# x1 turned in 32x32 blocks on VectorE and joined through DRAM, layer 3 one step later

## The chip, the cores and the metric

The kernel runs on one core of one Trainium2 chip. The metric is device time in microseconds. The kernel before takes 2611.45 us (median of 3 runs, 2611.25 to 2612.71).

## What is computed

128 graphs of 128 nodes with 512 features each go through two residual blocks. The first block holds a graph attention network of two layers, the second one a single layer; in the kernel these are layers 1, 2 and 3. Cut to what matters:

```python
# block 1: layer 1 has 4 heads of 256 features, layer 2 one head of 512
h  = elu(gat(x, mask_with_diagonal, W1, a_src1, a_dst1) + b1)
x1 = layernorm(x + gat(h, mask_with_diagonal, W2, a_src2, a_dst2) + b2)
# block 2: layer 3, one head of 512, mask without the diagonal
Wh  = x1 @ W3
e   = leaky(Wh @ a1 [:, None] + Wh @ a2 [None, :]);  e[adj == 0] = -9e15
att = softmax(e, axis=1)                    # over the node axis that the mask leaves
out = layernorm(x1 + leaky(att @ Wh))
```

A matmul contracts over the partitions, so `x1 @ W3` needs `x1` with its features on the partitions: the transposed `x1`.

## The kernel before

All weights stay in SBUF. Every fp32 operand of a matmul is split in a high and a low half (`*_hi`, made by ScalarE as a rounded copy, and `*_lo`, the rest, made by VectorE or GpSimd), and a product is three matmuls: hi*hi, hi*lo, lo*hi. The columns of a weight carry the attention vectors too, so one product gives the features and the two score terms of each node.

The work is a software pipeline over the graphs. Each engine runs a list of its own, `step(i)`, for i from 0 to 131 (`STEPS = B + 4`), written out by hand; the order within an engine is the order of the calls, and semaphores count graphs across engines. In step i layer 1's product works on graph i (`xw1`), the rest of layer 1 and layer 2's product on graph i-1 (`pt1`, `av1`, `ht`, `hw2`), layer 2's attention on graph i-2 (`pt2`, `av2`), layer 3's product on graph i-3 (`x1t`, `xw3`) and layer 3's attention, the last norm and the store on graph i-4 (`av3`, `residual3`, `normalise3`, `store_res`).

The score terms must lie along the free axis too. VectorE turns 32 columns (`att_xl`, `att_h`, `att_wh`, L722, L774, L834), SyncE writes them to DRAM (`columns1/2/3`) and reads them back to all partitions (`back1/2/3`), and GpSimd adds the mask (`scores1/2/3`, L974, L928, L948: `z1`, `z2`, `z3`). ScalarE makes `e` and `p` of them, VectorE the maxima (`negative_max`, L736). All DMAs are on SyncE's one queue, in the order of its list.

`x1` of a graph is made by ScalarE at the end of a step (`normalise2`, L650). In the next step TensorE transposes it in four 128x128 blocks into the PSUM bank `score` (`x1t`, L451), between the first and the second piece of `xw1`; ScalarE and VectorE make the halves from PSUM (`x1_halves`, L605; `x1_rest`, L826), and `xw3` follows after `av1`. `score` is shared with `pt1` and `av2`. The three banks `wide` are shared by `xw1` and `xw3`: `xw3` waits for `xl` of the step's own graph, which VectorE reads out of them (`bias_xl`, L728). `hw2` starts when the first halves of `ht` are made (`ht_rest`, L765).

Of the kernel before, what the change touches and what calls it, by code (L numbers as in the profile page):

```python
# [36 lines left out]
def resnorm_gat_kernel(nc, x, x_t, adj_t, w1, a_src1, a_dst1, b1, w2, a_src2, a_dst2, b2, w3, a3, out):  # L37
# [15 lines left out]
    RING = 5  # L53
    STEPS = B + 4

    with ExitStack() as ctx:
# [3 lines left out]
        def sem(name):  # L60
# [35 lines left out]
        y2, x1 = sb("y2", [P, D]), sb("x1", [P, 2, D])  # L96
# [14 lines left out]

        wide = ctx.enter_context(nc.psum_tensor("wide", [P, 3, 512], F32))
# [11 lines left out]
            for n in ("col1_out", "col2_out", "col3_out", "rows1_in", "rows2_in", "rows3_in"))  # L124

# [7 lines left out]
        (hw2_s, pt2_s, av2_s, x1t_s) = map(sem, ("hw2_s", "pt2_s", "av2_s", "x1t_s"))  # L133
# [19 lines left out]
        def live(g):  # L153
            return not isinstance(g, int) or 0 <= g < B
# [21 lines left out]
        a2_rows, a3_rows = res, x1  # L176
# [32 lines left out]
        def _(sp):  # L209
# [82 lines left out]

            def step(i, r):
                columns2(i - 2, r - 2)
                back2(i - 2, r - 2)
                load_adj(i + 2, r + 2)
                load_xt(i + 2, r + 2)
                columns1(i, r)
                back1(i, r)
                load_x(i, r)  # L300
                if is_step(i, 0):
                    load_part(PARTS3[1])
                columns3(i - 3, r - 3)
                back3(i - 3, r - 3)
                store_res(i - 4, r - 4)
# [23 lines left out]
        def _(pe):  # L329
# [11 lines left out]
            def xw1(g, r, kts):  # L341
# [4 lines left out]
                if kts[0] == 0:  # L346
# [5 lines left out]
                    wait(pe, wh_lo_s, g - 4)  # L352
# [10 lines left out]
            def pt1(g):  # L363

                if live(g):
                    wait(pe, p1_n_s, g)
                    wait(pe, x1_lo_s, g - 2)
# [40 lines left out]
            def hw2(g, kts):  # L408
# [3 lines left out]
                if kts[0] == 0:  # L412
# [3 lines left out]
                    wait(pe, lr3_s, g - 3)  # L416
# [28 lines left out]
            def x1t(g, r):  # L445

                c = r % 2
                if live(g):
                    wait(pe, x1_s, g)
                    for k in range(KT3):  # L450
                        mm = pe.transpose(score[:, k * P:(k + 1) * P], x1[:, c, k * P:(k + 1) * P],  # L451
                                          ident[:, :])
                    mm.then_inc(x1t_s, 1)

            def xw3(g, kts):
# [3 lines left out]
                if kts[0] == 0:  # L459
# [4 lines left out]
                    if before_end(g + 3):  # L464
                        wait(pe, xl_s, g + 3)
# [9 lines left out]
            def av3(g):  # L475

                if live(g):
# [4 lines left out]
                    if before_end(g + 2):  # L482
                        wait(pe, x2_lo_s, g + 2)
                    av_wide(pair[:, 0, :], p3_hi, p3_lo, wh_hi, wh_lo, av3_s)

            def step(i, r):
                xw1(i, r, [0])
                x1t(i - 3, r - 3)
                xw1(i, r, [1, 2])
                pt1(i - 1)  # L490
                xw1(i, r, [3])
                av3(i - 4)
                av1(i - 1)
                xw3(i - 3, [0, 1, 2])
                ht(i - 1, 0)
                xw3(i - 3, [3])
# [9 lines left out]
        def _(act):  # L506
# [94 lines left out]
            def x1_halves(g):  # L601
                if live(g):
                    wait(act, x1t_s, g)
                    wait(act, xw3_s, g - 1)
                    act.activation(x1_hi[:, :], score[:, :], ACT.Copy).then_inc(x1_hi_s, 1)  # L605
# [40 lines left out]
            def normalise2(g, r):  # L646
                if live(g):
                    wait(act, nmr2_s, g)
                    wait(act, y3_s, g - 2)
                    act.activation(x1[:, r % 2, :], y2[:, :], ACT.Identity, bias=ln2[:, 14:15],  # L650
# [10 lines left out]
            def step(i, r):  # L661
                x2_halves(i - 2)
                x1_halves(i - 3)
                xt_halves(i + 1, r + 1)
                leaky3(i - 4)
                exp3(i - 4)
                p3_halves(i - 4)
# [3 lines left out]
                leaky_out3(i - 4)  # L671
# [5 lines left out]
                root_guess(i - 4, ln3, mv3_s, lnv3_s, guess3_s)  # L677
# [3 lines left out]
                wh_halves(i - 3)  # L681
                normalise3(i - 4, r - 4)
# [18 lines left out]
        def _(dve):  # L701
# [120 lines left out]
            def x1_rest(g):  # L822
                if live(g):
                    wait(dve, x1_hi_s, g)
                    wait(dve, xw3_s, g - 1)
                    dve.tensor_tensor(x1_lo[:, :], score[:, :], x1_hi[:, :], ALU.subtract).then_inc(x1_lo_s, 1)  # L826
# [23 lines left out]
            def step(i, r):  # L850
                att_h(i - 2, r - 2)
                denominator(i - 1, den1, rden1, p1_s, H, p1_n_s, rden1_s)
                x2_rest(i - 2)
                x1_rest(i - 3)
# [184 lines left out]
```

## Time and profile before

| | |
|---|---|
| median of the timed runs | 2611.45 us |
| the profiled execution | 2608.03 us |
| its span, first to last instruction | 2606.2 us |
| TensorE busy | 2488.2 us (95%) |
| VectorE busy | 1850.8 us (71%) |
| ScalarE busy | 1874.7 us (72%) |
| GpSimd busy | 1352.7 us (52%) |
| granted TensorE clock, mean | 0.989 |
| DMA, queue of SyncE | 167.97 MB, 20.7% of 16 engines' time |

The page names five engines: PE is TensorE (PEld its weight loads), DVE VectorE, ACT ScalarE, POOL GpSimd, SP SyncE, which issues the DMAs. Busy shares are over the whole span. L336 is the line of the helper for all split products, so a product is told by its tiles: `wide<-w_hi,xt_hi` is `xw1`, `pair<-w_hi,ht_hi` is `hw2`, `wide<-w_hi,x_hi` is `xw3`. In a row of idle time, what stands behind the arrow is what ended it.

### The profile page before, as it was taken

What the parts mean: (1) busy time and instruction counts of PE and PEld (TensorE: products, weight loads), DVE (VectorE), ACT (ScalarE), POOL (GpSimd) and SP (SyncE); (2) the same over time, 40 slices, a digit from 0 to 9 for tenths busy, and PEclk for the clock granted to TensorE, in tenths of its full rate; (3) what the DMA queues carried; (4) which work ended last, traced back from release to release, by engine and by line L of the source; (5) the groups of instructions that cost most, each with busy time, mean ns of one, the idle gap of its engine ahead of it and who ended that gap; (6) DMA issues with size and microseconds to landing.
All of it is one profiled execution on the core that took longest, in us unless ns stands there. A gap on an engine that the chain in (4) does not pass through costs nothing.

```text
span 2606.2 us, 58767 instructions
## 1 busy us (share of the span) xinstructions
PE 2488.2 (95%) x18304; PEld 2417.4 (93%) x18304; DVE 1850.8 (71%) x4724; ACT 1874.7 (72%) x4750; POOL 1352.7 (52%) x1302
## 2 busy tenths in 40 slices
PE   2899999999999999999999999999999999999995
PEld 2899999999999999999999999999999999999994
DVE  7577777777777777777776776777777776776774
ACT  2577777777777777777777777777777777777774
POOL 6455555555555555555555555555555555555551
PEclk8999999999999999999999999999999999999997
DMA  4122122222222122221222122221222122122110
GB/s 153 45 68 64 63 71 62 63 71 61 63 71 62 63 71 62 63 72 61 63 71 63 62 72 61 63 71 62 63 69 64 63 72 61 63 71 62 63 62 22
DMA packets 138693, 171.73 MB, mean 66 GB/s; under 512 B 20752, under 2 KB 69904, under 8 KB 138384
## 3 DMA queue, kind: packets, MB, share of 16 engines
q1 hardware_dynamic: 138384, 167.97, 20.7%
q8 instruction: 149, 2.44, 0.4%
q14 instruction: 160, 1.31, 0.2%
HBM read 133.96 MB, written 33.95 MB: 64 GB/s over the span
## 4 chain that ended last, share of the span: by engine, by line
issue 35%; PE 33%; POOL 22%; ACT 5%; DVE 4%; DMA 1%; POOLq 0%; SPq 0%; DVEq 0%; ACTq 0%
PE wide L336 14%; PE pair L336 11%; POOL xl_lo L982 7%; POOL p_n L921 3%; POOL x_b L934 3%; POOL y L967 2%; POOL mask L955 2%; PE heads L389 2%; ACT lr L637 2%; POOL z L928 2%; POOL z L948 1%; POOL mask L959 1%; DVE ht_lo L765 1%; PE score L432 1%; PE pair L432 1%
## 5 line engine op out<-in xcount | busy, mean ns | idle before, releaser
L336 PE MATMUL pair<-w_hi,ht_hi 128*128 128x258 f32 x2048 | 422.6, 288 | 35.3 <-DVE ht_lo L765 35.3
L336 PE MATMUL pair<-w_lo,ht_hi 128*128 128x258 f32 x2048 | 414.9, 284 | 0.0
L336 PE MATMUL pair<-w_hi,ht_lo 128*128 128x258 f32 x2048 | 414.4, 283 | 0.0
L336 PEld LDWEIGHTS pair<-w_hi,ht_hi 128*128 128x128 f32 x2048 | 325.2, 189 | 73.5 <-issue 62.1
L982 POOL TENSOR_TENSOR xl_lo<-xl,xl_hi 128x1024 fp32r<-128x1024 f32 x128 | 304.8, 2381 | 159.1 <-ACT xl_hi L532 159.1
L336 PE MATMUL wide<-w_hi,xt_hi 128*128 128x344 f32 x1536 | 348.1, 335 | 40.0 <-POOL w_lo L915 28.7
L336 PE MATMUL wide<-w_lo,xt_hi 128*128 128x344 f32 x1536 | 327.7, 322 | 0.0
L336 PE MATMUL wide<-w_hi,xt_lo 128*128 128x344 f32 x1536 | 325.4, 320 | 0.0
L336 PEld LDWEIGHTS pair<-w_hi,ht_lo 128*128 128x128 f32 x2048 | 320.0, 191 | 0.0
L336 PEld LDWEIGHTS pair<-w_lo,ht_hi 128*128 128x128 f32 x2048 | 317.8, 190 | 0.0
L967 POOL TENSOR_TENSOR y<-lr,x 128x512 f32<-128x512 f32 x128 | 164.7, 1287 | 253.5 <-ACT lr L637 253.5
L921 POOL TENSOR_TENSOR p_n<-p,rden 128x512 f32<-128x512 f32 x128 | 133.4, 1042 | 312.1 <-DVE rden L742 312.1
L336 PEld LDWEIGHTS wide<-w_hi,xt_hi 128*128 128x128 f32 x1536 | 243.2, 190 | 40.2 <-issue 40.2
L336 PEld LDWEIGHTS wide<-w_hi,xt_lo 128*128 128x128 f32 x1536 | 260.1, 189 | 0.0
L336 PEld LDWEIGHTS wide<-w_lo,xt_hi 128*128 128x128 f32 x1536 | 258.3, 189 | 0.0
L942 POOL TENSOR_TENSOR xt_lo<-xt,xt_hi 128x512 fp32r<-128x512 f32 x128 | 165.5, 1293 | 134.0 <-ACT xt_hi L526 133.9
L757 DVE SCALAR_TENSOR_TENSOR h<-ex,heads 128x512 f32<-128x512 f32 x256 | 175.9, 688 | 67.6 <-ACT ex L564 67.3
L336 PE MATMUL wide<-w_hi,x_hi 128*128 128x258 f32 x1024 | 220.3, 297 | 0.4 <-DVE xl L728 0.4
L571 ACT ACTIVATE ht_hi<-heads 128x512 fp32r<-128x512 f32 x256 | 153.6, 600 | 81.4 <-PE heads L405 81.1
L540 ACT ACTIVATE e<-z,att 128x128 f32<-128x128 f32 x512 | 164.1, 391 | 65.3 <-POOL z L974 65.2
L974 POOL TENSOR_TENSOR z<-rows,mask 128x512 f32<-128x512 f32 x128 | 150.5, 1175 | 114.0 <-DMA rows<-att_d 114.0
L336 PE MATMUL wide<-w_lo,x_hi 128*128 128x258 f32 x1024 | 209.6, 286 | 0.0
(113 smaller groups left out, 6402.6 us busy)
## 6 DMA issues: line engine op xcount, KB each, us to landing
xt<-in_x_t SPq DMA_DIRECT2D x128, 256.0 KB, 3.2
rows<-att_d SPq DMA_DIRECT2D x128, 256.0 KB, 3.4
x_in<-in_x SPq DMA_DIRECT2D x128, 256.0 KB, 3.6
out<-res SPq DMA_DIRECT2D x128, 256.0 KB, 3.1
rows<-att_d SPq DMA_DIRECT2D x256, 64.0 KB, 3.1
adj<-in_adj_t SPq DMA_DIRECT2D x128, 64.0 KB, 3.1
att_d<-att1t SPq DMA_DIRECT2D x512, 0.5 KB
w_raw<-in_w SPq DMA_DIRECT2D x9, 512.0 KB, 3.7
```

Source lines behind the costliest of these rows:

```text
L336: mm = pe.matmul(d, lhs[a], rhs[b](ch), start=(k == 0 and n == 0), stop=(k == kts - 1 and n == 2), skip_group_check=True)
L389: pe.matmul(heads[:, half, (k % 2) * F:(k % 2 + 1) * F], p1_hi[:, k, :], v[:, k * F:(k + 1) * F], start=(k % 2 == 0 and n == 0), stop=Fals ...
L432: mm = pe.matmul(dst, a[:, :], b[:, :, :].rearrange("p a b -> p (a b)")[:, 0:D], start=(n == 0), stop=(n == 2), skip_group_check=True)
L540: last = act.activation(e1[:, k, :], z1[:, k, :], ACT.Prelu, bias=att1[:, H + k:H + k + 1], alpha=SLOPE)
L571: act.activation(ht_hi[:, half * 512:(half + 1) * 512], heads[:, half, :], ACT.Copy, bias=-1.0).then_inc(ht_hi_s, 1)
L757: dve.scalar_tensor_tensor(out=h[:, cols], in0=ex[:, cols], scalar=1.0, in1=heads[:, b, :], op0=ALU.min, op1=ALU.max).then_inc(h_s, 1)
L921: pool.tensor_tensor(p1_n[:, :, :], p1[:, :, :], rden1[:, :].unsqueeze(2).broadcast_to([P, H, N]), ALU.mult).then_inc(p1_n_s, 1)
L934: pool.tensor_tensor(x_b2[:, r % 2, :], x_in[:, r % 2, :], b2_rows[:, :], ALU.add).then_inc(x_b2_s, 1)
L942: pool.tensor_tensor(xt_lo[:, c, :], xt[:, c, :], xt_hi[:, c, :], ALU.subtract).then_inc(xt_lo_s, 1)
L967: pool.tensor_tensor(y3[:, :], lr3[:, :], x1[:, r % 2, :], ALU.add).then_inc(y3_s, 1)
L974: pool.tensor_tensor(z1[:, :, :], rows1[:, :, :], mask0[:, r % RING, :].unsqueeze(1).broadcast_to([P, H, N]), ALU.add).then_inc(z1_s, 1)
L982: pool.tensor_tensor(xl_lo[:, :], xl[:, 0:HF], xl_hi[:, :], ALU.subtract).then_inc(xl_lo_s, 1)
```

## The change

Three things. First, `x1` is no longer transposed by TensorE. VectorE turns each 32x32 block of it in place (`turn_x1`), SyncE writes the turned blocks to DRAM (`blocks_out`, one store of 256 KB) and reads them back in four loads (`blocks_back`), one for each 32 partitions, that put the blocks in their places; each piece of such a load is a run of 32 floats, 128 bytes. The result is the transposed `x1` in SBUF (`x1_t`). Second, its halves are made from SBUF: `x1_halves` by ScalarE late in the step, `x1_rest` by GpSimd instead of VectorE. Third, as this way is longer, layer 3 moves back by one step: its product works on graph i-4, its attention on graph i-5, `newton` and `normalise3` of layer 3 go to the front of step i for graph i-6, and the store of that graph stands ahead of `columns1`. The rings of masks and of `x1` get one more buffer, and the waits that name a distance in graphs are set to the new one. STEPS becomes B + 6.

```diff
-    RING = 5
-    STEPS = B + 4
+    RING = 6
+    STEPS = B + 6
...
-        y2, x1 = sb("y2", [P, D]), sb("x1", [P, 2, D])
+        y2, x1 = sb("y2", [P, D]), sb("x1", [P, 3, D])
+        x1_blocks, x1_t = sb("x1_blocks", [P, D]), sb("x1_t", [P, D])
...
+        x1_d = nc.dram_tensor("x1_d", (2, N, D), F32, kind="Internal").ap()
...
+            def blocks_out(g, r):
+                c = r % 2
+                if live(g):
+                    wait(sp, x1b_s, g)
+                    wait_dma(sp, x1t_in, g - 2, c, 4)
+                    sp.dma_start(x1_d[c], x1_blocks[:, :]).then_inc(x1_out[c], 16)
+
+            def blocks_back(g, r):
+                c = r % 2
+                if live(g):
+                    wait_dma(sp, x1_out, g, c)
+                    wait(sp, x1_hi_s, g - 1)
+                    wait(sp, x1_lo_s, g - 1)
+                    for q in range(4):
+                        sp.dma_start(
+                            x1_t[32 * q:32 * q + 32, :].rearrange("i (k b j) -> i k b j", k=KT3, b=4),
+                            x1_d[c].rearrange("(b i) (k q j) -> q i k b j", b=4, k=KT3, q=4)[q]).then_inc(x1t_in[c], 16)
+
             def step(i, r):
+                blocks_out(i - 3, r - 3)
                 columns2(i - 2, r - 2)
                 back2(i - 2, r - 2)
+                blocks_back(i - 3, r - 3)
                 load_adj(i + 2, r + 2)
                 load_xt(i + 2, r + 2)
+                store_res(i - 6, r - 6)
                 columns1(i, r)
                 back1(i, r)
                 load_x(i, r)
                 if is_step(i, 0):
                     load_part(PARTS3[1])
-                columns3(i - 3, r - 3)
-                back3(i - 3, r - 3)
-                store_res(i - 4, r - 4)
+                columns3(i - 4, r - 4)
+                back3(i - 4, r - 4)
...
-                    wait(pe, wh_lo_s, g - 4)
+                    wait(pe, wh_lo_s, g - 5)
...
-                    wait(pe, x1_lo_s, g - 2)
+                    wait(pe, y2_s, g - 2)
...
-                    wait(pe, lr3_s, g - 3)
+                    wait(pe, lr3_s, g - 4)
...
-            def x1t(g, r):
-
-                c = r % 2
-                if live(g):
-                    wait(pe, x1_s, g)
-                    for k in range(KT3):
-                        mm = pe.transpose(score[:, k * P:(k + 1) * P], x1[:, c, k * P:(k + 1) * P],
-                                          ident[:, :])
-                    mm.then_inc(x1t_s, 1)
...
-                    if before_end(g + 3):
-                        wait(pe, xl_s, g + 3)
+                    if before_end(g + 4):
+                        wait(pe, xl_s, g + 4)
...
-                    if before_end(g + 2):
-                        wait(pe, x2_lo_s, g + 2)
+                    if before_end(g + 3):
+                        wait(pe, x2_lo_s, g + 3)
...
             def step(i, r):
-                xw1(i, r, [0])
-                x1t(i - 3, r - 3)
-                xw1(i, r, [1, 2])
+                xw1(i, r, [0, 1, 2])
                 pt1(i - 1)
                 xw1(i, r, [3])
-                av3(i - 4)
+                av3(i - 5)
                 av1(i - 1)
-                xw3(i - 3, [0, 1, 2])
+                xw3(i - 4, [0, 1, 2])
                 ht(i - 1, 0)
-                xw3(i - 3, [3])
+                xw3(i - 4, [3])
                 pt2(i - 2)
                 ht(i - 1, 1)
...
-            def x1_halves(g):
-                if live(g):
-                    wait(act, x1t_s, g)
+            def x1_halves(g, r):
+                if live(g):
+                    wait_dma(act, x1t_in, g, r, 4)
                     wait(act, xw3_s, g - 1)
-                    act.activation(x1_hi[:, :], score[:, :], ACT.Copy).then_inc(x1_hi_s, 1)
+                    act.activation(x1_hi[:, :], x1_t[:, :], ACT.Copy).then_inc(x1_hi_s, 1)
...
                     wait(act, nmr2_s, g)
-                    wait(act, y3_s, g - 2)
-                    act.activation(x1[:, r % 2, :], y2[:, :], ACT.Identity, bias=ln2[:, 14:15],
+                    wait(act, y3_s, g - 3)
+                    wait(act, x1b_s, g - 3)
+                    act.activation(x1[:, r % 3, :], y2[:, :], ACT.Identity, bias=ln2[:, 14:15],
                                    scale=ln2[:, 13:14]).then_inc(x1_s, 1)
...
             def step(i, r):
                 x2_halves(i - 2)
-                x1_halves(i - 3)
                 xt_halves(i + 1, r + 1)
-                leaky3(i - 4)
-                exp3(i - 4)
-                p3_halves(i - 4)
+                leaky3(i - 5)
+                normalise3(i - 6, r - 6)
+                exp3(i - 5)
+                p3_halves(i - 5)
                 p1_halves(i - 1)
                 leaky2(i - 2)
                 exp2(i - 2)
-                leaky_out3(i - 4)
+                leaky_out3(i - 5)
                 elu_exp(i - 1, 0)
                 elu_exp(i - 1, 1)
                 if is_step(i, 0):
                     attention_hi(PARTS2)
                 xl_halves(i)
-                root_guess(i - 4, ln3, mv3_s, lnv3_s, guess3_s)
+                root_guess(i - 5, ln3, mv3_s, lnv3_s, guess3_s)
                 ht_halves(i - 1, 0)
                 p2_halves(i - 2)
                 ht_halves(i - 1, 1)
-                wh_halves(i - 3)
-                normalise3(i - 4, r - 4)
+                wh_halves(i - 4)
+                x1_halves(i - 3, r - 3)
...
-            def x1_rest(g):
-                if live(g):
-                    wait(dve, x1_hi_s, g)
-                    wait(dve, xw3_s, g - 1)
-                    dve.tensor_tensor(x1_lo[:, :], score[:, :], x1_hi[:, :], ALU.subtract).then_inc(x1_lo_s, 1)
+            def turn_x1(g, r):
+                if live(g):
+                    wait(dve, x1_s, g)
+                    wait_dma(dve, x1_out, g - 1, r - 1)
+                    dve.transpose(x1_blocks[:, :], x1[:, r % 3, :]).then_inc(x1b_s, 1)
...
             def step(i, r):
+                turn_x1(i - 3, r - 3)
                 att_h(i - 2, r - 2)
                 denominator(i - 1, den1, rden1, p1_s, H, p1_n_s, rden1_s)
                 x2_rest(i - 2)
-                x1_rest(i - 3)
-                negative_max(i - 4, e3[:, :], nmax3[:, :], e3_s, nmax3_s, p3_s, 1)
-                denominator(i - 4, den3, rden3, p3_s, 1, p3_lo_s, rden3_s)
-                p3_rest(i - 4)
+                newton(i - 6, ln3, guess3_s, step3_s, factor3_s, rstd3_s, nmr3_s, res_s)
+                negative_max(i - 5, e3[:, :], nmax3[:, :], e3_s, nmax3_s, p3_s, 1)
+                denominator(i - 5, den3, rden3, p3_s, 1, p3_lo_s, rden3_s)
+                p3_rest(i - 5)
                 p1_rest(i - 1)
                 negative_max(i - 2, e2[:, :], nmax2[:, :], e2_s, nmax2_s, p2_s, 1)
                 att_xl(i, r)
                 bias_xl(i)
                 denominator(i - 2, den2, rden2, p2_s, 1, y2_s, rden2_s)
                 elu(i - 1, 0)
-                statistics(i - 4, ln3, y3, y3_s, bn3_s, mv3_s)
+                statistics(i - 5, ln3, y3, y3_s, bn3_s, mv3_s)
                 elu(i - 1, 1)
                 if is_step(i, 0):
                     attention_columns(PARTS2[3:], vectors2_in)
@@ -869,12 +883,11 @@
                     attention_columns(PARTS3[:1], vectors3_in)
                 if is_step(i, 1):
                     attention_columns(PARTS3[1:], vectors3_in)
-                newton(i - 4, ln3, guess3_s, step3_s, factor3_s, rstd3_s, nmr3_s, res_s)
                 ht_rest(i - 1, 0)
                 p2_rest(i - 2)
-                att_wh(i - 3, r - 3)
+                att_wh(i - 4, r - 4)
                 ht_rest(i - 1, 1)
-                wh_rest(i - 3)
+                wh_rest(i - 4)
                 residual2(i - 2, r - 2)
...
-                    pool.tensor_tensor(y3[:, :], lr3[:, :], x1[:, r % 2, :], ALU.add).then_inc(y3_s, 1)
+                    pool.tensor_tensor(y3[:, :], lr3[:, :], x1[:, r % 3, :], ALU.add).then_inc(y3_s, 1)
...
+            def x1_rest(g):
+                if live(g):
+                    wait(pool, x1_hi_s, g)
+                    wait(pool, xw3_s, g - 1)
+                    pool.tensor_tensor(x1_lo[:, :], x1_t[:, :], x1_hi[:, :], ALU.subtract).then_inc(x1_lo_s, 1)
...
-                residual3(i - 4, r - 4)
+                residual3(i - 5, r - 5)
...
-                scores3(i - 3, r - 3)
+                x1_rest(i - 3)
+                scores3(i - 4, r - 4)
```

## Rows read from the trace of the kernel before

**Rows 1.** The page, busy time, share of the span and instructions of each engine.

```profile
PE 2488.2 (95%) x18304; PEld 2417.4 (93%) x18304; DVE 1850.8 (71%) x4724; ACT 1874.7 (72%) x4750; POOL 1352.7 (52%) x1302
```

**Rows 2.** Waits: engine, line, releaser; us in total, times, longest us.

```profile
POOL z L948 <- DMA rows<-att_d: 226.2, 128, 9.3
...
PE pair L336 <- DVE ht_lo L765: 35.3, 128, 4.6
...
POOL z L928 <- DMA rows<-att_d: 12.0, 8, 5.6
```

**Rows 3.** Timeline of PE, one step: start, duration, line, tiles, count, idle before.

```profile
1311.39 0.63 PE L336 MATMUL wide<-w_hi,xt_hi 128*128 128x344 f32 x3
...
1312.33 0.63 PE L336 MATMUL wide<-w_hi,xt_lo 128*128 128x344 f32 x3
1312.80 0.60 PE L451 MATMUL score<-ident,x 128*128 128x128 f32 x4
...
1313.71 0.63 PE L336 MATMUL wide<-w_lo,xt_hi 128*128 128x344 f32 x3
...
1320.07 0.41 PE L336 MATMUL wide<-w_hi,x_hi 128*128 128x258 f32 x2
...
1324.37 0.48 PE L336 MATMUL pair<-w_hi,ht_hi 128*128 128x258 f32 x2 [0.23 <-DVE ht_lo L765]
...
1330.92 0.63 PE L336 MATMUL wide<-w_hi,xt_hi 128*128 128x344 f32 x3
```

**Rows 4.** Timeline of ACT in that step.

```profile
1310.68 0.82 ACT L650 ACTIVATE x<-y,ln 128x512 f32<-128x512 f32 x1
...
1317.62 0.40 ACT L585 ACTIVATE e<-z,att 128x128 f32<-128x128 f32 x1 [0.32 <-POOL z L928]
...
1326.40 1.28 ACT L540 ACTIVATE e<-z,att 128x128 f32<-128x128 f32 x4 [0.44 <-POOL z L974]
```

**Rows 5.** Timeline of DVE in that step.

```profile
1311.66 0.20 DVE L774 STREAM_TRANSPOSE att2t<-pair 128x32 f32<-128x32 f32 x1
...
1318.46 1.19 DVE L728 TENSOR_TENSOR xl<-wide,b_rows 128x1032 f32<-128x1032 f32 x1
...
1328.47 0.69 DVE L736 TENSOR_REDUCE nmax<-e 128x4 f32<-128x512 f32 x1
```

**Rows 6.** Timeline of SP in that step: DMA issues and the time that SP spends on them.

```profile
1311.90 0.50 SPq L268 DMA_DIRECT2D att_d<-att2t  x1
1313.47 0.31 SPq L276 DMA_DIRECT2D rows<-att_d  x1
...
1318.57 2.08 SPq L252 DMA_DIRECT2D att_d<-att1t  x4
...
1326.57 0.42 SPq L244 DMA_DIRECT2D out<-res  x1
```

**Rows 7.** Timeline of SP at the end of the span.

```profile
2563.69 0.31 SPq L276 DMA_DIRECT2D rows<-att_d  x1
```

**Rows 8.** Timeline of POOL at the end of the span.

```profile
2566.51 0.43 POOL L928 TENSOR_TENSOR z<-rows,mask 128x128 f32<-128x128 f32 x1 [5.57 <-DMA rows<-att_d]
```

**Rows 9.** Timeline of POOL in the step of rows 3.

```profile
1317.11 0.48 POOL L928 TENSOR_TENSOR z<-rows,mask 128x128 f32<-128x128 f32 x1
...
1325.20 1.17 POOL L974 TENSOR_TENSOR z<-rows,mask 128x512 f32<-128x512 f32 x1 [0.84 <-DMA rows<-att_d]
```

**Rows 10.** The page, groups of instructions: POOL's subtraction over 512 columns in SBUF.

```profile
L942 POOL TENSOR_TENSOR xt_lo<-xt,xt_hi 128x512 fp32r<-128x512 f32 x128 | 165.5, 1293 | 134.0 <-ACT xt_hi L526 133.9
```

**Rows 11.** Windows: busy us of PE, PEld, DVE, ACT, POOL; PEclk, DMA share, GB/s.

```profile
1316.00:1317.00 1.00, 1.00 (x10) 0.98 (x9) 0.65 (x1) 0.61 (x2) 1.00 (x1) 1.00 0.75 270
...
1319.00:1320.00 1.00, 1.00 (x11) 1.00 (x10) 0.72 (x2) 0.88 (x2) 0.50 (x1) 1.00 0.01 1
```

**Rows 12.** Timeline of PE at the end of the span: layer 3's attention, two rounds.

```profile
2582.94 0.76 PE L432 MATMUL pair<-wh_hi,p_hi 128*128 128x512 f32 x1 [3.20 <-ACT p_hi L631]
...
2596.62 0.77 PE L432 MATMUL pair<-wh_hi,p_hi 128*128 128x512 f32 x1 [7.73 <-DVE p_lo L847]
```

More of the change, by code:

```diff
@@ L124, in resnorm_gat_kernel @@
             for n in ("col1_out", "col2_out", "col3_out", "rows1_in", "rows2_in", "rows3_in"))
+        x1_out, x1t_in = ([sem(f"{n}_{c}") for c in range(2)] for n in ("x1_out", "x1t_in"))
         ident_zero, ident_made, consts_made = sem("ident_zero"), sem("ident_made"), sem("consts_made")
@@ L132, in resnorm_gat_kernel @@
         (xw1_s, pt1_s, av1_s, ht_s) = map(sem, ("xw1_s", "pt1_s", "av1_s", "ht_s"))
-        (hw2_s, pt2_s, av2_s, x1t_s) = map(sem, ("hw2_s", "pt2_s", "av2_s", "x1t_s"))
+        (hw2_s, pt2_s, av2_s, x1b_s) = map(sem, ("hw2_s", "pt2_s", "av2_s", "x1b_s"))
         (xw3_s, av3_s) = map(sem, ("xw3_s", "av3_s"))
@@ L175, in resnorm_gat_kernel @@
         a1_rows = (h, ex)
-        a2_rows, a3_rows = res, x1
+        a2_rows, a3_rows = res, x1[:, 0:2, :]
         scratch = (y3, lr3, y2)
```

## Prediction

> **What bounds the kernel now.** I read the page first: TensorE is busy for 95% of the span [rows 1]. That alone does not say that its work is the bound, so the waits come next: in 128 graphs TensorE loses 35.3 us to `ht_lo`, 0.28 us a step, and otherwise only at the two ends [rows 2]. Then TensorE's timeline of one step in the middle: it runs from 1311.39 to 1330.92, 19.53 us, without a hole but one of 0.23 us ahead of `hw2` [rows 3]. So a step is as long as TensorE's list, as long as everything that it waits for keeps coming early enough. How early was the last thing to read: the timelines of ScalarE, VectorE, SyncE and GpSimd over that step. Below, t counts from 1311.39, the start of `xw1`.
>
> **What TensorE saves.** The four transposes of `x1` stand between the first and the second piece of `xw1`. Groups of three matmuls follow each other after 0.47 us (1312.33 to 1312.80); over the transposes the next two groups begin 1.38 us after the one ahead (1312.33 to 1313.71) where 2 x 0.47 = 0.94 would do [rows 3]. The transposes cost 0.44 us a step, their own time and the slower group behind them. In the 124 steps that hold all three layers this is 54.6 us.
>
> **What is put ahead of the other waits.** `turn_x1` is now first in VectorE's step. It needs `x1`, which ScalarE ends at 1310.68 + 0.82 = 1311.50, t = 0.11 [rows 4], so it can start at 0.15. No row shows a turn of 512 columns. From below: a reduction over 512 columns in SBUF takes 0.69 us; from above: sixteen turns of 32 columns at 0.20 us, 3.2 us [rows 5]. The turn is one instruction, so I take 0.72 us, the first row and a little more: 0.15 to 0.87. `att_h` stood here at 0.20 and its turned columns ended at 0.27 + 0.20 = 0.47 [rows 5]; now they end near 1.08.
>
> SyncE has a new first item too. `blocks_out` waits for the turn, so it is issued at 0.91 and takes 0.42 us as the store of `res` does, also 256 KB out; `columns2`, queued behind it, goes out at 1.39 where it stood at 0.51. That, not the 1.08, is what counts. `back2` came 1.57 us after `columns2` [rows 6]; I add 0.05 us for the 256 KB in the DMA queues ahead of four runs of 128 bytes: 3.01. With nothing else to hold it, GpSimd's `z2` starts 2.82 us after `back2`'s issue (2563.69 to 2566.51 in the last step) [rows 7, 8]. So `z2` runs from 5.83 to 6.31. Before it ran from 5.72 to 6.20, and its rows had mostly lain ready (12.0 us of waiting in eight steps [rows 2, 9]). Its own `x_b2` ahead of it is no longer last, as `xt_hi` loses `x1_hi` in front of it. `leaky2` started at 6.23 behind `z2`, after 0.32 us of idleness [rows 4]; now at 6.34. All that ScalarE and VectorE have in order behind it moves by +0.11: `nmax2`, the columns of `att1`, `xl` (ends at 7.07 + 1.19 = 8.26, now 8.37 [rows 5]).
>
> **What that leaves of the saving.** TensorE would reach `xw3` at 8.68 - 0.44 = 8.24. `xw3` overwrites the bank that `xl` reads, so it waits until about 8.41. The step gains 0.27 us, not 0.44. ScalarE's way to `hw2` gives a little more (0.33), so the wait for `xl` decides. 124 x 0.27 = 33.5 us.
>
> **What I cost at nothing.** The halves of `x1`: ScalarE reads SBUF instead of PSUM late in the step, in the place of `normalise3`. GpSimd gets `x1_rest`, 1.29 us like `xt_lo` [rows 10], in the 1.77 us a step (226.2 / 128) in which it waited for `rows3` [rows 2]; without that cover `z3`, and then `p1_n`, would be late by the rest. `newton3` and `normalise3` in front of the step take the place of `x1_rest` and `x1_halves` there, with the wait on TensorE gone. The two ring sizes and the later wait indices bind nothing.
>
> **The DMAs.** `blocks_out` lands some 3.1 us after its issue (the load of `rows2`, a quarter of its bytes, needed 2.82), at 4.0. Four `blocks_back` at 0.5 us of issue each (as one of the four of `columns1`, 2.08 / 4 [rows 6]) bring SyncE to 6.0, `adj`, `xt` and now `res` to 7.45; `columns1` stood at 7.18 and its columns come at 7.30, so 7.5. They bring 2048 packets of 128 bytes, 128 on each of 16 DMA engines. The one row with such packets alone shows a share of 0.01 for 1 GB/s, some 8 packets in a microsecond: 0.16 us of engine time, with the rounding 10 to 30 ns each [rows 11]. I take 20 ns: 2.6 us for each engine. If the engines take one queue's transfers in order, they start behind `rows2`, at about 5.85, and end at 8.45; `adj`, `xt` and `res` behind them, 576 KB, take 2.1 us at the 270 GB/s of the busiest row [rows 11], 10.55. The last packets of `columns1` are due at about 10.4, so they lose 0.15. `z1`, which came 6.63 us after `columns1` (1318.57 to 1325.20 [rows 6, 9]), comes at 14.1 to 14.3 instead of 13.8. Before, `e1` ended at 1326.40 + 1.28 = 1327.68 and `nmax1`, which needs it, began 0.79 us later, at 1328.47 [rows 4, 5]; 0.27 of these go with the shorter step, so `z1` may come until some 14.3. That leaves nearly nothing, the thinnest place of the change.
>
> By the Trainium skill ("DMA: Bandwidth & Descriptors", section Specifications), a transfer wants runs of at least 512 bytes, and below that the engine reads, modifies and writes. If that doubled a packet's time here it would be rival 1 with 40 ns, priced there; the row above is of stores to DRAM and shows no such doubling, but these runs end in SBUF, which no row shows.
>
> **The two ends.** Layer 3 comes a step later, so the end has one more round of it. A round there, from `av3` to `av3`, is 2596.62 - 2582.94 = 13.7 us [rows 12]; the turn and `blocks_out` ahead of `columns2` add some 0.9 us in the last-but-one round: +14.6. Nothing hides it: TensorE is idle there. The start of the pipeline gains perhaps 1 us, which I leave out.
>
> **Sum.** 2606.2 - 33.5 + 14.6 = 2587.3 us of span; 1.8 us lie around the span (2608.03 against 2606.2), so 2589.1. The median of the timed runs is 2611.45, 3.4 above the profiled execution; the same change of -18.9 gives **2592.5**. Its own range: no saving left on the steps 2626, all 0.44 us kept 2571.5.
>
> **Rivals.**
> 1. *Slower: the packets hold up `columns1`.* All DMAs are on SyncE's queue; if its transfers go in order, `columns1`, and with it `rows1`, `z1`, the scores and `x1`, waits behind the 128-byte packets. It decides from about 22 ns a packet. At 30 ns the store ends at 5.85 + 3.84 + 2.1 = 11.8, 1.4 late, 0.2 of it covered: 1.2 - 0.27 = +0.93 us a step, 2611 + 14.6 + 115 = 2741. At 40 ns, 2.5 - 0.27 = 2.2 us a step: 2900. Four issues of 0.8 us instead of 0.5 would do much the same as 30 ns. For it: the queue was empty at this time before, and now 256 KB in 128-byte runs and a store stand in it. Against it: the one row of such packets. Chance 0.25.
> 2. *The turn, or the way through DRAM behind it, is longer.* A turn of 1.2 us (twice a column's time) or a `columns2` held by 0.4 us makes +0.11 into +0.5: 2626 + 124 x 0.15 = 2645; half of it, 2620. (The far end of 3.2 us would be +2.2 us a step, 2900; I give it no more than 0.02 of the chance.) For it: no row has either. Against it: 0.20 us for 32 columns leaves little room for more than a column's time each. Chance 0.22.
> 3. *The whole saving is kept,* as `z2` and `xl` come no later: 2571.5. For it: `leaky2` has 0.3 us of idleness ahead of it. Against it: `blocks_out` stands ahead of `columns2` in SyncE's order, whatever it costs. Chance 0.08.
>
> **How the numbers follow.** The forecast has 0.45. Timing of this kernel can tell about 0.2%, 5 us, from no change. Faster: 0.40 of the forecast's 0.45, and rival 3: 0.48. Within 0.2%: 0.05 of the forecast, 0.05 of rival 2, 0.02 of rival 1: 0.12. Slower: the rest, 0.40. The range goes from rival 3, 2570, to 2665, which takes in rival 2 and the mild part of rival 1; some 0.15 of rival 1 lies above.
>
> **What would show it.** Right: no transposes of `x1` on TensorE, steps of 19.2 to 19.3 us, a new wait of `xw3` for `xl` of under 0.2 us a step, `z2` starting right after its rows and no longer after `x_b2`, a turn of about 0.7 us, and one round more at the end. Wrong: `z1` after 14.3, a step above 19.4 us, `nmax1` waiting for `e1`, issues of `blocks_back` above 0.7 us each, or packets of 128 bytes above 22 ns.

## The result, and the profile after

The changed kernel takes 2667.93 us (median of 4 runs, 2659.84 to 2675.16) against 2611.77 before: ratio 1.0214, 95% interval 1.0183 to 1.0244. It is slower, as the whole interval lies above 1; 2592.5 was forecast, with a range of 2570 to 2665. The profiled execution took 2670.09 us, its span is 2668.3 (2606.2 before), 62.1 us more. By the starts of `xw1` in the trace, these are +43.3 us in the 123 steps that hold all three layers (19.89 us a step in the mean, 19.54 before; -33.5 us was forecast), +17.0 from the start of the last `xw1` to the end (100.0 against 83.0; +14.6 was forecast) and +1.8 at the start. The granted TensorE clock is 1.00 over these steps in both traces, its level of 2.4 GHz, so it has no part in the difference.

TensorE, from the page (busy us, share, instructions), and from the chain of waits (us in total, times, longest):

```profile
PE 2468.5 (93%) x17792; PEld 2372.6 (89%) x17792; DVE 1743.9 (65%) x4724; ACT 1826.4 (68%) x4750; POOL 1508.6 (57%) x1430
```
```profile
POOL z L987 <- DMA rows<-att_d: 271.7, 127, 4.1
ACT e L552 <- POOL z L987: 217.7, 126, 4.2
POOL z L941 <- DMA rows<-att_d: 167.9, 128, 7.3
PE wide L360 <- DVE xl L741: 51.9, 107, 1.6
DVE nmax L749 <- ACT e L552: 39.0, 58, 2.4
PE pair L360 <- DVE ht_lo L778: 36.8, 128, 5.6
```

512 matmul instructions are gone, and TensorE's share has fallen too. `ht_lo` costs what it did [rows 2]. New is the wait of `xw3` (`wide`) for `xl`, in 107 of 128 graphs. The first and the third line say where it comes from: GpSimd waits longer for the rows of the scores of layer 1 (L987, 114.0 us before), and now in every step for those of layer 2 (L941), for which it had waited in eight steps only [rows 2]. Both end with the landing of a DMA, so the subtraction that GpSimd took over (`x1_rest`) is not what makes `z1` and `z2` late. `nmax1` waits for `e1` in 58 graphs (L749), which the prediction had among the signs of its being wrong.

In each of the 123 steps the next `xw1` starts 10.89 to 10.93 us after `xw3`, 10.92 in the mean (10.86 before). So what the steps lost, they lost ahead of `xw3`: 8.98 us into the step in the mean, 8.68 before.

One of the short steps, from 1311.14 to 1330.60, 19.46 us: TensorE's timeline (start, duration, instruction, idle time ahead), to be read beside [rows 3]; t counts from the start of `xw1`, as in the prediction.

```profile
1311.14 0.63 PE L360 MATMUL wide<-w_hi,xt_hi 128*128 128x344 f32 x3
...
1319.67 0.48 PE L360 MATMUL wide<-w_hi,x_hi 128*128 128x258 f32 x2
1319.99 0.41 PE L360 MATMUL wide<-w_lo,x_hi 128*128 128x258 f32 x2
...
1324.05 0.48 PE L360 MATMUL pair<-w_hi,ht_hi 128*128 128x258 f32 x2 [0.23 <-DVE ht_lo L778]
...
1330.60 0.63 PE L360 MATMUL wide<-w_hi,xt_hi 128*128 128x344 f32 x3
```

`xw3` starts at t = 8.53 (8.68 before); its second group follows after 0.32 us where later ones take 0.24. VectorE and SyncE in the same step, beside [rows 5, 6]:

```profile
1311.29 0.71 DVE L839 STREAM_TRANSPOSE x_blocks<-x 128x512 f32<-128x512 f32 x1 [0.88 <-ACT x L663]
...
1318.33 1.19 DVE L741 TENSOR_TENSOR xl<-wide,b_rows 128x1032 f32<-128x1032 f32 x1
```
```profile
1312.03 0.32 SPq L302 DMA_DIRECT2D x_d<-x_blocks  x1
1312.44 0.49 SPq L272 DMA_DIRECT2D att_d<-att2t  x1
1314.15 0.31 SPq L280 DMA_DIRECT2D rows<-att_d  x1
1314.57 2.66 SPq L311 DMA_DIRECT2D x_t<-x_d  x4
1317.27 0.62 SPq L242 DMA_DIRECT2D adj<-in_adj_t  x1
1317.99 0.38 SPq L230 DMA_DIRECT2D xt<-in_x_t  x1
1318.42 0.43 SPq L248 DMA_DIRECT2D out<-res  x1
1318.95 2.15 SPq L256 DMA_DIRECT2D att_d<-att1t  x4
```

The turn takes 0.71 us; `xl` ends at t = 8.38. The four `blocks_back` take 2.66 us of issue, and `columns1` goes out at 7.81, right behind the store of `res`: SyncE's list, no longer `att1t`, sets it. SyncE's waits for `att1t`, before and after:

```profile
SPq L252 <- DVE att1t L722: 481.2, 128, 9.2
```
```profile
SPq L256 <- DVE att1t L735: 16.2, 5, 9.4
```

This is a short step; 21 of the 123 are no longer than it. The median is 19.67 us, the best 19.39, and single ones reach 21.87. How a long one comes about is seen at 911.23 and in the step behind it, which begins at 930.69 and takes 21.53 us; SyncE, GpSimd, ScalarE, VectorE and TensorE in turn:

```profile
918.09 1.57 SPq L230 DMA_DIRECT2D xt<-in_x_t  x1
919.70 0.43 SPq L248 DMA_DIRECT2D out<-res  x1
920.23 2.39 SPq L256 DMA_DIRECT2D att_d<-att1t  x4
923.72 0.33 SPq L264 DMA_DIRECT2D rows<-att_d  x1
...
927.08 1.17 POOL L987 TENSOR_TENSOR z<-rows,mask 128x512 f32<-128x512 f32 x1 [3.17 <-DMA rows<-att_d]
...
928.27 1.28 ACT L552 ACTIVATE e<-z,att 128x128 f32<-128x128 f32 x4 [2.72 <-POOL z L987]
...
931.23 0.82 ACT L663 ACTIVATE x<-y,ln 128x512 f32<-128x512 f32 x1
...
932.08 0.71 DVE L839 STREAM_TRANSPOSE x_blocks<-x 128x512 f32<-128x512 f32 x1 [0.88 <-ACT x L663]
...
938.66 0.42 POOL L941 TENSOR_TENSOR z<-rows,mask 128x128 f32<-128x128 f32 x1 [1.93 <-DMA rows<-att_d]
...
941.30 0.48 PE L360 MATMUL wide<-w_hi,x_hi 128*128 128x258 f32 x2 [1.33 <-DVE xl L741]
```

One issue takes 1.57 us instead of 0.38. `columns1` goes out at t = 9.00, `z1` starts at 15.85, `e1` and `x1` end late, the turn of the next step starts at 1.39 instead of 0.15, `z2` at 7.97, `xw3` at 10.61. Before the change such issues cost little: of 24 above 1.0 us, 23 fell on the store of `res`, the last item of SyncE's step, and the longest of the 123 steps took 19.93 us.

### The profile page after: what moved, and what is told of

It reads as the page before. It is cut to its first block, busy times and chain, and to the rows that moved or that the text cites. A ratio compares the mean times of both kernels' runs of the same rounds, so it can differ in the third digit from the quotient of the medians.

```text
span 2668.3 us, 58887 instructions
## 1 busy us (share of the span) xinstructions
PE 2468.5 (93%) x17792; PEld 2372.6 (89%) x17792; DVE 1743.9 (65%) x4724; ACT 1826.4 (68%) x4750; POOL 1508.6 (57%) x1430
## 4 chain that ended last, share of the span: by engine, by line
issue 45%; POOL 33%; PE 10%; DVE 4%; ACT 4%; DMA 1%; POOLq 1%; SPq 0%; ACTq 0%; DVEq 0%
POOL xl_lo L1001 10%; POOL x_b L947 5%; PE wide L360 4%; POOL p_n L934 4%; POOL x_lo L995 4%; PE pair L360 3%; POOL y L980 3%; POOL mask L968 3%; POOL z L941 2%; POOL z L961 2%; ACT e L597 1%; ACT lr L649 1%; DVE nmax L749 1%; DVE y L724 1%; DMA rows<-att_d 1%
## 5 line engine op out<-in xcount | busy, mean ns | idle before, releaser
L360 PE MATMUL wide<-w_hi,xt_hi 128*128 128x344 f32 x1536 | 336.8, 327 | 40.8 <-POOL w_lo L928 28.4
L987 POOL TENSOR_TENSOR z<-rows,mask 128x512 f32<-128x512 f32 x128 | 149.5, 1168 | 271.7 <-DMA rows<-att_d 271.7
L360 PE MATMUL wide<-w_hi,x_hi 128*128 128x258 f32 x1024 | 229.2, 305 | 53.9 <-DVE xl L741 51.9
L778 DVE SCALAR_TENSOR_TENSOR ht_lo<-heads,ht_hi 128x512 fp32r<-128x512 f32 x256 | 176.9, 691 | 150.3 <-ACT ht_hi L583 150.2
L749 DVE TENSOR_REDUCE nmax<-e 128x1 f32<-128x128 f32 (+1 forms) x384 | 159.9, 417 | 118.2 <-ACT e L597 70.3
L360 PEld LDWEIGHTS wide<-w_hi,x_hi 128*128 128x128 f32 x1024 | 159.2, 192 | 76.2 <-issue 75.6
L562 ACT ACTIVATE p<-e,nmax 128x128 f32<-128x128 f32 x512 | 199.8, 391 | 30.4 <-DVE nmax L749 26.6
```

The source lines that it names most:

```text
L360: mm = pe.matmul(d, lhs[a], rhs[b](ch), start=(k == 0 and n == 0), stop=(k == kts - 1 and n == 2), skip_group_check=True)
L562: act.activation(p1[:, k, :], e1[:, k, :], ACT.Exp, bias=nmax1[:, k:k + 1], accum_out=den1[:, k:k + 1]).then_inc(p1_s, 1)
L749: dve.tensor_reduce(nmax, e, AX.X, ALU.max, negate=True).then_inc(nmax_s, 1)
L778: dve.scalar_tensor_tensor(out=ht_lo[:, cols], in0=heads[:, half, :], scalar=-1.0, in1=ht_hi[:, cols], op0=ALU.add, op1=ALU.subtract).then ...
L987: pool.tensor_tensor(z1[:, :, :], rows1[:, :, :], mask0[:, r % RING, :].unsqueeze(1).broadcast_to([P, H, N]), ALU.add).then_inc(z1_s, 1)
```

## The experiments

Theory 1: SyncE's issues ahead of `columns1` make it, `z1` and the next `x1` late. Theory 2: the 128-byte packets load the DMA engines. Theory 3: turn and `blocks_out` at the head of the step make `z2`, `xl` and `xw3` late.

**The shift of layer 3 alone** (`shift_only`), from the kernel before:

```
+x1_halves(i - 3, r - 3)           # at its old place, into x1_hi[:, r % 2, :]
-xw3(i - 3, [0, 1, 2])
+xw3(i - 4, r - 4, [0, 1, 2])
-av3(i - 4)
+av3(i - 5)
```

> The kernel before with layer 3 one step later and nothing else: TensorE still turns x1 with its four transposes, at their old place, into halves kept two deep, and no block goes through DRAM. If the shift costs the one round more at the end and nothing else: steps of 19.53 us as before, the stretch from the start of the last xw1 to the end 13.7 us longer, 2625 us (2622 to 2629). If the shift itself disturbs the steps (layer 3's DMAs and its work on ScalarE and VectorE fall on other places), a part of the 43 us that the steps lost is here too: 2640 to 2665.

2624.31 us, 1.0051 of before (1.0036 to 1.0066), mean step 19.54. The shift costs the longer end, 13 us by the medians (in its trace 98.2 us from the last `xw1` to the end, 83.0 before), and nothing in the steps. `newton`, `normalise3` and the store of layer 3 stand at their old places here, so this run does not test their move to the front of the step.

**TensorE's saving alone** (`no_turn`), from the kernel before:

```
-xw1(i, r, [0])
-x1t(i - 3, r - 3)
-xw1(i, r, [1, 2])
+xw1(i, r, [0, 1, 2])
 def x1_halves(g):
-    wait(act, x1t_s, g)
+    wait(act, x1_s, g)
```

> The kernel before with the four transposes of x1 left out and nothing put in their place: the halves of x1 are taken from what stands in the same bank, so layer 3 works on other numbers. It prices what TensorE can save at most by this change. If TensorE's list is the whole bound, a step falls from 19.53 to 19.09 us and the time to 2611 - 55 = 2556. If xw3 then waits for xl, which ends at 8.26, and starts slowly after that wait as it did in the changed kernel, a step is 19.25 to 19.35 and the time 2575 to 2588; that would put a good part of the saving that was missed on the old order around xl and not on the way through DRAM.

2555.57 us, 0.9792 (0.9774 to 0.9809). TensorE's timeline, one step:

```profile
1191.15 0.63 PE L336 MATMUL wide<-w_hi,xt_hi 128*128 128x344 f32 x3
...
1199.37 0.40 PE L336 MATMUL wide<-w_hi,x_hi 128*128 128x258 f32 x2
...
1203.66 0.48 PE L336 MATMUL pair<-w_hi,ht_hi 128*128 128x258 f32 x2 [0.24 <-DVE ht_lo L753]
...
1210.21 0.63 PE L336 MATMUL wide<-w_hi,xt_hi 128*128 128x344 f32 x3
```

19.06 us, without a wait for `xl`; `xw3` starts at 8.22. The whole 0.44 us can be had (mean step 19.11, 19.54 before). With the shift's 13 us the change could have come to 2568; the other 100 us of the changed kernel lie in the turn, the way through DRAM and what was moved for them.

**The loads behind back1** (`loads_late`), from the changed kernel:

```
-load_adj(i + 2, r + 2)
-load_xt(i + 2, r + 2)
-store_res(i - 6, r - 6)
 columns1(i, r)
 back1(i, r)
 load_x(i, r)
+load_adj(i + 2, r + 2)
+load_xt(i + 2, r + 2)
+store_res(i - 6, r - 6)
```

> The changed kernel with three items of SyncE's list moved: the loads of adj and xt and the store of res stand behind the load of x and no longer ahead of columns1. Theory 1, SyncE's issues ahead of columns1 make it late: columns1 goes out at 7.2 to 7.4 us of the step and no longer at 7.8 to 8.4, z1 starts at 14.0 to 14.3 (mean 15.26 in the changed kernel), mean steps of 19.5 to 19.55, 2620 to 2630 us. Theory 2, the 128-byte packets hold up the transfers behind them: columns1 is issued earlier, but its landing takes that much longer, z1 stays at 15 us and above in the mean, 2655 to 2670. Theory 3, the turn and the store of the blocks at the head of the step are what costs: z2 stays as late and irregular as it is, 2650 to 2668.

2682.27 us, 1.0272 (1.0255 to 1.0289): slower still, and outside all three ranges. `columns1` went out at 7.28 in an undelayed step, as theory 1 has it, yet `z1` came at 15.53 in the mean. The page's list of DMA issues (count, KB each, median us from issue to landing), changed kernel first:

```profile
rows<-att_d SPq DMA_DIRECT2D x128, 256.0 KB, 3.4
```
```profile
rows<-att_d SPq DMA_DIRECT2D x128, 256.0 KB, 4.4
```

`rows1` lands 1.0 us later, with 576 KB issued behind it that stood ahead of it in the changed kernel. None of the three theories had that.

**Plain rows** (`four_plain`, `one_plain`), from the changed kernel:

```
 for q in range(4):
-    sp.dma_start(x1_t[32*q:32*q + 32, :].rearrange(...), x1_d[c].rearrange(...)[q])
+    sp.dma_start(x1_t[32*q:32*q + 32, :], x1_d[c][32*q:32*q + 32, :])
```
```
-for q in range(4): ...
+sp.dma_start(x1_t[:, :], x1_d[c])
```

> The changed kernel with the four loads of the blocks as plain rows: the same 256 KB in four loads of 32 rows, but each row one run of 2 KB instead of sixteen of 128 bytes. The blocks are not put together, so layer 3 works on other numbers. Theory 1 (SyncE's issues): the four issues stay; with 0.6 us and more each columns1 stays late, 2655 to 2670; if a plain row's issue is as short as that of the store of res, 0.42, columns1 comes 0.9 us earlier and the time is 2625 to 2635. Theory 2 (packets): 2048 packets become 128, way through DRAM regular again, 2620 to 2635 whatever the issues take; the issue times tell the two apart. Theory 3 (head of the step): 2650 to 2668.

> The changed kernel with one load of 128 plain rows of 2 KB in the place of the four loads of 128-byte runs: neither the packets nor three of the four issues. The blocks are not put together, so layer 3 works on other numbers. Theories 1 and 2 both: columns1 at 7.2 to 7.3 us, z1 at 14.0 to 14.2, steps of 19.40 to 19.45, 2613 to 2622 us. Theory 3, the turn and the store of the blocks ahead of columns2 cost the step by themselves: mean steps of 19.6 and more, 2640 to 2660.

2648.14 us (1.0140, 1.0125 to 1.0155) and 2740.91 us (1.0494, 1.0474 to 1.0514). SyncE's timelines, the four loads and the one:

```profile
1347.77 1.76 SPq L311 DMA_DIRECT2D x_t<-x_d  x4
```
```profile
1386.55 0.31 SPq L280 DMA_DIRECT2D rows<-att_d  x1
1386.97 0.37 SPq L310 DMA_DIRECT2D x_t<-x_d  x1
```

Shorter issues, 0.44 us each, and 128 packets for 2048 bring `columns1` to 7.57 in the mean (8.38) and make `z1` 1.0 us earlier, worth 20 us; with issues this short, theory 1 had 2625 to 2635. The single load has no short runs and one issue, and is the slowest of all, far above every range: with 256 KB at once behind `back2`, `z2` comes at 6.82 in the mean (6.33 in the changed kernel), 3.7 us after `back2` (2.9). The turn starts at 0.15 there, so none of this comes from a late `x1`. Theory 2 keeps at most the 20 us of `four_plain`, which it shares with the shorter issues; what counts more is how much is issued right behind a load that the scores wait for.

**The store of res back at the end** (`store_end`) and **a new order** (`reordered`, `reordered_sync_only`), from the changed kernel:

```
 load_xt(i + 2, r + 2)
-store_res(i - 6, r - 6)
 columns1(i, r)
 ...
 back3(i - 4, r - 4)
+store_res(i - 6, r - 6)
```
```
 # SyncE's list, both
-blocks_out, columns2, back2, blocks_back, adj, xt, res, columns1, back1, x, columns3, back3
+columns2, blocks_out, back2, adj, xt, blocks_back, columns1, back1, x, columns3, back3, res
 # VectorE, reordered only
-turn_x1(i - 3, r - 3)
 att_h(i - 2, r - 2)
 denominator(i - 1, ...)
+turn_x1(i - 3, r - 3)
```

> The changed kernel with the store of res alone moved back to the end of SyncE's list: one issue of 0.43 us less ahead of columns1. Theory 1 (SyncE's issues ahead of columns1 make it late): columns1 at 7.3 to 7.4 us, no longer SyncE-bound in most steps, z1 at 14.1 to 14.5, the lateness that comes with z1 gone; what is left is the lateness of z2: mean steps of 19.55 to 19.65, 2632 to 2645. If the bytes on the engines count and not the issues: the same 256 KB are moved elsewhere in the step, behind back3, and z3 is late instead; 2655 to 2668.

> The changed kernel with two orders changed. On VectorE the turn stands behind att_h and the denominators of layer 1. On SyncE the list is columns2, blocks_out, back2, adj, xt, blocks_back, columns1, back1, x, columns3, back3, and the store of res at the end. So columns2 goes out at 0.51 us as before the change, the store of the blocks fills the wait for its landing, back2 goes out at 2.1, and 0.9 us of other issues stand between it and the blocks' loads. If the places in these two lists cost the time and neither the packets nor the bytes: z2 at 5.7 or earlier, columns1 at 7.2, xl no later than 8.26, z1 at 14.0, steps of 19.1 to 19.3 without scatter, 2570 to 2605 us: under the kernel before. If the 128-byte packets load the engines whatever the order is: z2 and z1 stay irregular, mean steps of 19.6 and more, 2640 to 2665.

> The changed kernel with SyncE's list alone in the order columns2, blocks_out, back2, adj, xt, blocks_back, columns1, back1, x, columns3, back3, store of res; on VectorE the turn stays first. Now columns2 goes out near 1.05 us, back2 at 2.65, z2 comes at 5.5 to 5.8. If SyncE's order is the whole loss, this is as good as the kernel with VectorE's order changed too, within 5 us. If the turn ahead of att_h costs by itself, 0.1 to 0.3 us a step more than that kernel: 12 to 37 us.

2641.92 (1.0121, 1.0105 to 1.0137), 2618.67 (1.0033, 1.0021 to 1.0045) and 2639.09 us (1.0111, 1.0095 to 1.0127). One issue of 0.43 us less ahead of `columns1` is worth 26 us, as theory 1 said, though `columns1` came at 7.72 in the mean and not at 7.3 to 7.4. The turn's place is worth another 20, as theory 3 said: behind `att_h`, `columns2` is back at 0.51 and the store of the blocks fits into the wait for its landing. But `reordered` missed its 2605: `z2` starts 3.7 us after `back2` (2.9 in the changed kernel). `adj` and `xt` now stand right behind it, which the next runs test.

**What stands behind back2** (`little_back`, `back_apart`, `back_apart_x`, `xt_behind_back2`). All four have the turn behind `att_h`, as `reordered` has. The first cuts the blocks' loads of `reordered` to a sixteenth part; the others move lines of SyncE:

```
 # little_back
+sp.dma_start(x1_t[32*q:32*q + 32, 0:32], x1_d[c][32*q:32*q + 32, 0:32])
 # reordered
 columns2, blocks_out, back2, adj, xt, blocks_back, columns1, back1, x, columns3, back3, res
 # back_apart
 columns2, blocks_out, back2, blocks_back, adj, columns1, back1, x, columns3, xt, back3, res
 # back_apart_x
 columns2, blocks_out, back2, blocks_back, adj, columns1, back1, columns3, xt, back3, res, x
 # xt_behind_back2
 columns2, blocks_out, back2, xt, blocks_back, adj, columns1, back1, columns3, back3, res, x
```

> The reordered kernel with its four loads of the blocks cut to 32 of 512 columns of each row, so 16 KB in 128 packets where 256 KB in 2048 were loaded; the halves of x1 are taken from x1 itself and layer 3 works on other numbers. The four issues and the store of the blocks stay. It prices the bytes and packets of these loads. If they hold up rows2 and columns1: z2 at 5.3 to 5.5, steps of 19.1, 2570 to 2580. If the store of the blocks, adj and xt around back2 do it: 2600 to 2615.

> The reordered kernel (2619 us) with SyncE's list changed once more: columns2, blocks_out, back2, blocks_back, adj, columns1, back1, x, columns3, xt, back3, store of res. Now nothing is issued for 1.6 us behind back2, and 256 KB less ahead of columns1. Theory A, rows2 is late because what is issued right behind back2 shares the DMA engines with it: z2 starts 2.9 to 3.1 us after back2's issue, at 5.0 to 5.3, and no longer 3.7 after it; xl is early, xw3 waits for nothing, steps of 19.08 to 19.15, 2572 to 2585 us. Theory B, the loads of 128-byte runs hold up rows2 and rows1 wherever they stand: z2 stays near 5.9 and the time at 2610 to 2625.

> As the kernel with back2 left alone, with the load of x moved too, from behind back1 to the end of SyncE's list. By theory A rows1 then lands sooner as well: z1 starts 2.9 to 3.1 us after back1 and no longer 3.4, so at 13.2 to 13.5; as z1 is not last there, the time is the same as with x behind back1, within 4 us, unless z1 was still late in some steps: then up to 10 us less. By theory B no change of z1.

> The best kernel so far (2584 us) with one line moved: the load of xt, 256 KB, is issued right behind back2 and no longer between columns3 and back3. SyncE has 1.2 us of waiting at that place, so its issue of 0.43 us delays no other issue. If a transfer that is issued later slows one that was issued before it: z2 starts 3.5 to 3.8 us after back2's issue and no longer 3.2, xw3 waits for xl again, 2592 to 2610 us. If transfers of one queue pass in their order: z2 as it was, z3 earlier by what xt no longer takes, the time the same within 4 us.

`little_back` 2609.48 us (0.9998, 0.9989 to 1.0008): with the bytes and packets of the blocks' loads gone and 0.95 us of their issue with them (1.72 us for 2.67), but `adj` and `xt` behind `back2`, 9 us are won, and `z2` is still 3.65 us behind `back2`. `back_apart` 2587.04 (0.9912, 0.9897 to 0.9927), `back_apart_x` 2583.70 (0.9899, 0.9884 to 0.9913): both about 1% under the kernel before, their intervals below 1. Theory A holds in size, though the distance fell to 3.2 us, not to 3.1 or less, and the time of the first stayed 2 us above its range. In the second `z1` came 3.2 us after `back1` (3.4 in the first), at 13.9 in the mean, where 13.2 to 13.5 was expected. `xt_behind_back2` differs from `back_apart_x` by one line and takes 2612.09 us (1.0005, 0.9996 to 1.0014), 28 us more, a little above the range. SyncE, GpSimd and TensorE of these two, one step each, first `back_apart_x` (from 1290.02), then `xt_behind_back2` (from 1305.77):

```profile
1292.15 0.38 SPq L280 DMA_DIRECT2D rows<-att_d  x1
1293.74 2.66 SPq L311 DMA_DIRECT2D x_t<-x_d  x4
...
1295.51 0.43 POOL L941 TENSOR_TENSOR z<-rows,mask 128x128 f32<-128x128 f32 x1 [0.80 <-DMA rows<-att_d]
...
1298.28 0.41 PE L360 MATMUL wide<-w_hi,x_hi 128*128 128x258 f32 x2
```
```profile
1307.91 0.38 SPq L280 DMA_DIRECT2D rows<-att_d  x1
1308.39 0.40 SPq L230 DMA_DIRECT2D xt<-in_x_t  x1
1309.51 2.68 SPq L311 DMA_DIRECT2D x_t<-x_d  x4
...
1311.51 0.43 POOL L941 TENSOR_TENSOR z<-rows,mask 128x128 f32<-128x128 f32 x1 [1.03 <-DMA rows<-att_d]
...
1314.14 0.48 PE L360 MATMUL wide<-w_hi,x_hi 128*128 128x258 f32 x2
```

The blocks' loads go out 1.59 and 1.60 us after `back2`, so SyncE lost nothing. `z2` starts 3.36 and 3.60 us after it (3.21 and 3.61 in the mean of all steps), and `xw3` 8.26 and 8.37 us into its step (8.34 and 8.54).

## Why the prediction was wrong, point by point

- **TensorE saves 0.44 us: right.** `no_turn`: 19.07 against 19.53 us.
- **The turn, `blocks_out`, `columns2`, `back2`, `z2`, `xl`: right in a short step.** Forecast 0.72 us for the turn, `columns2` at 1.39, `back2` 3.01, `z2` 5.83, `xl`'s end 8.37; measured 0.71, 1.30, 3.01, 5.89, 8.38. That `back2` fits to 0.01 is luck: `columns2` came 0.09 us earlier than forecast, and `back2` 1.71 us behind it instead of 1.62.
- **"It waits until about 8.41": wrong, the smaller part of the miss in the steps.** `xw3` starts 0.15 us after `xl`'s end in every step, where the sum had 0.04, and its first group after the wait takes 0.32 us for 0.24. So a short step gained 0.07 us where 0.27 was forecast. In the mean `xw3` comes 2.65 us after `z2` (2.58 forecast) and the next `xw1` 10.92 after `xw3` (10.85): 0.14 us a step, 17 us. A wait of TensorE cost more here than its length; [rows 3] had a sign of it at `hw2`, where I read the 0.23 and not that the first group behind it is slow.
- **Four issues "at 0.5 us" and "`z1` may come until some 14.3": wrong, the larger part.** Each issue took 0.66, `adj` behind them 0.62 (0.42 before). By luck that was partly hidden: the store of the blocks landed after 2.0 us and not 3.1, so the loads went out at 3.43 and not at 4.0. `columns1` went out at 7.8 instead of 7.5, and `z1` came at 14.5 in short steps, 15.26 in the mean.
- **A typical step, summed over 124: wrong, as the change closes a ring that the sum did not follow.** The turn waits for `x1`, SyncE's list for the turn, `columns1` for SyncE's list, `z1` for `columns1`, and the `x1` that stands behind `e1` on ScalarE for `z1`. Its medians are 7.68 us from the turn to `columns1`, 6.84 on to `z1` and 5.02 on to the next turn, together 19.54, where TensorE's list needs 19.07. In 85 of 122 steps the next turn starts 5.00 to 5.05 us after `z1`, so `z1` sets it, and a long issue or a late landing goes on into the next step. In the mean the turn starts at 0.45 instead of 0.15, some 36 us over the steps, and `z2` follows it after 5.88 us instead of 5.68, 25 us. I called this the thinnest place, and then summed a typical step over 124. `four_plain`, `store_end` and `reordered` take 20 to 49 us of it back without touching TensorE; in the first two the turn starts at 0.17 and 0.22.
- **"If the engines take one queue's transfers in order": wrong in the sense in which the sum used it, that a transfer is not slowed by what is issued behind it.** `xt_behind_back2` (`z2` 0.4 us later) and `loads_late` (`rows1` 1.0 us later) show the opposite. In the changed kernel it cost little, as `z2` came 2.9 us after `back2` where 2.82 was forecast. So SyncE's order has two rules and the sum had one: not too much issue time ahead of a load on the chain, not too many bytes right behind it. By the Trainium skill ("DMA: Bandwidth & Descriptors", section Queues, rings and completion order), a later transfer's data may finish before an earlier one's on the same engine. No run here shows that: in `xt_behind_back2` `xt` landed more than half a us after `rows2`.
- **Packets of 20 ns: mis-sized, on the safe side.** In the changed kernel, while only blocks are loaded (0.5 us from 1316.5):

```profile
DMA packets 585, 0.08 MB, mean 152 GB/s; under 512 B 577, under 2 KB 585, under 8 KB 585
...
q1 hardware_dynamic: 585, 0.08, 94.7%
```

  0.5 x 16 x 0.947 / 585 = 13 ns each. The Trainium skill ("DMA: Bandwidth & Descriptors", section Specifications) has runs under 512 bytes read, modified and written; the 40 ns that I allowed for this case are not borne out by the 13. Rival 1 had the right place, `columns1`, with the wrong cause: mainly issues and not packets, and 0.66 us each was enough where it named 0.8. Rival 2 had the right path: all that the steps lost came through `z2`, `xl` and `xw3`.
- **The end: +14.6 forecast, +17.0 measured.** The extra round was right (`shift_only`: +15.2 in its trace, +13.0 by the medians). That the rest is the slower way of the last steps is not shown.

The three parts, 36, 25 and 17 us, are distances between the forecast's step and the mean step of the trace; with their rounding they make up the 76.8 us missed in the steps (43.3 + 33.5). How much of the first two comes from single long issues and late landings, and how much from the length of the ring itself, no run separates.

## What to carry to other kernels

When a change shortens the engine that is the bound, price every chain that was just covered by it, and follow it until it ends. Where it comes back to its own start in the next step, add it up as a ring: a ring as long as the step turns each late transfer into step time, and a sum over typical steps does not see that. In a list of DMA issues, keep the microsecond right behind a small load that somebody waits for free of large ones, and put large ones where a landing is waited for anyway; here that order, with the turn's place on VectorE, was worth 84 us (2668 to 2584) with the same work on every engine. Try the order before judging the idea.

## What the hardware showed that was not expected

- Some transfers land late when instructions are loaded. In `back_apart_x` the store of the blocks lands 2.0 us after its issue, but 3.3 to 4.2 in 10 of 128 graphs, and in each of the ten a 16 KB packet of the instruction queue falls into it; one falls into 5 of the other 118. SyncE at such a place, where `x_t` would otherwise have gone out at about 200.3, 1.59 us behind `back2`, and the DMA queues (packets, MB, share) in the 2.5 us from 198:

```profile
198.31 0.31 SPq L302 DMA_DIRECT2D x_d<-x_blocks  x1
198.71 0.70 SPq L280 DMA_DIRECT2D rows<-att_d  x1
202.06 2.66 SPq L311 DMA_DIRECT2D x_t<-x_d  x4
```
```profile
q1 hardware_dynamic: 183, 0.27, 29.7%
q8 instruction: 1, 0.02, 3.7%
```

  That step takes 19.25 us and the next 19.89, where short ones take 19.07. The Trainium skill ("Runtime: NRT & Kernel Launch", section Terms) says that an engine's instruction memory is refilled in blocks of 16 KB, which agrees with the packet's size. No run took these loads away; that they cause the lateness is argued from ten of ten against 5 of 118.
- An issue on SyncE takes longer for short runs (0.66 us for 32 rows in 128-byte runs, 0.44 plain), and the issue behind it too (`adj` 0.62 for 0.42).
- The single issues of 1.1 to 1.8 us go with the same packets. In the changed kernel, behind the first 119 us, such a packet is under way in 12 of the 14 issues above 1.0 us and in 96 of the other 2245; before the change in 23 of 24 and in 134 of 1598. Around the issue of 918.09 above (window from 917.5 to 919.7):

```profile
q8 instruction: 1, 0.02, 3.5%
```

  It starts at 918.06 and takes 1.23 us. Which of the two holds up the other is not shown, nor how much of the changed kernel's loss goes back to these packets.
